# Key parts stored once, small products loaded by the group, and the sends of maxima issued by ScalarE

### What is the reference?

```python
x = x + attn_a(layernorm(x))      # 16 heads of 8, LoRA projections, causal, S = 1024
x = x + ffn(layernorm(x))         # 8 experts, top 2
x = x + attn_b(layernorm(x))      # keys and values from a latent of 32, with biases, causal
x = x + ffn(layernorm(x))

scores = einsum('bhqd,bhkd->bhqk', q, k) / sqrt(8)
attn = softmax(where(causal, scores, -inf))
ctx = einsum('bhqk,bhkd->bhqd', attn, v)
```

### What was edited?

The three key parts are stored once each (three stores a chunk instead of five); the query parts are stored one product at a time (nine stores instead of five). In DRAM the rows now lie by head, product and dimension, so the rows of a head in SBUF are ordered by product. The stacked key rows are put together when they are loaded, one DMA for each run of neighbouring parts. Large products are still loaded in two halves, small ones for a whole group. SyncE issues 24 loads a group instead of 16. ScalarE waits for its own copy of the maxima and issues the two sends of each turn on its own queue. The tile qL is laid out by slot and position.

```diff
+PLACE_OF = (lambda part: part, lambda part: PARTS - 1 - part)
+STORES = [len(LARGE) + len(SMALL), PARTS]
+KEY_RUNS = [places(products, 1) for products in (LARGE, SMALL)]
...
+def load_rows(sp, dst, dram, n, first, g, r, columns, done):
+    sp.dma_start(dst, bass.AP(dram.tensor, ((g * HG + r) * n + first) * S + columns[0],
+                              [[S, dst.shape[0]], [ROWG * n * S, SLOTS], [1, columns[1]]])).then_inc(done, 16)
...
+def load_large(sp, k, loaded, g, par, half):
+    cols = slice(half * CH, (half + 1) * CH)
+    for r in range(ROWG):
+        load_rows(sp, k["qL"][par][64 * r:64 * r + LROWS, :, cols], k["qL_dram"], LROWS, 0, g, r, (half * CH, CH),
+                  loaded["large"][half][par])
+        for product, place, n in KEY_RUNS[0]:
+            row = 64 * r + product * HD
+            load_rows(sp, k["kL"][par][row:row + n * HD, :, cols], k["k_dram"], PARTS * HD, place * HD, g, r,
+                      (half * CH, CH), loaded["large"][half][par])
...
+def load_small(sp, k, loaded, g, par):
+    for r in range(ROWG):
+        for half in range(2):
+            load_rows(sp, k["qS"][par][64 * r:64 * r + SROWS, half, :, :], k["qS_dram"], SROWS, 0, g, r, (half * CH, CH),
+                      loaded["small"][par])
+        for product, place, n in KEY_RUNS[1]:
+            row = 64 * r + product * HD
+            load_rows(sp, k["kS"][par][row:row + n * HD, :, :], k["k_dram"], PARTS * HD, place * HD, g, r, (0, S),
+                      loaded["small"][par])
...
@@ project, SyncE
-                for s, names in enumerate((("qL", "qS"), ("kL", "kS"))):
-                    sp.wait_ge(third_done, 2 * c + s + 1)
-                    for name, runs in zip(names, PLACES[s]):
-                        for row, slot, n in runs:
-                            sp.dma_start(k[name + "_dram"][seq, :, row:row + n, cols],
-                                         parts[(2 * c + s) % 4][:, slot:slot + n, :]).then_inc(stored[s][c % 2], 16)
+                sp.wait_ge(third_done, 2 * c + 1)
+                for name, products in (("qL", LARGE), ("qS", SMALL)):
+                    for product, (part, _) in enumerate(products):
+                        sp.dma_start(k[name + "_dram"][seq, :, product, :, cols],
+                                     parts[2 * c % 4][:, PLACE_OF[0](part), :]).then_inc(stored[0][c % 2], 16)
+                sp.wait_ge(third_done, 2 * c + 2)
+                for place in range(PARTS):
+                    sp.dma_start(k["k_dram"][seq, :, place, :, cols],
+                                 parts[(2 * c + 1) % 4][:, place, :]).then_inc(stored[1][c % 2], 16)
...
@@ attention, SyncE
-            def step(g, par, first, last, half_done=lambda: None):
-                sp.wait_ge(st_free, use_base(g) + use_at("turn", 1, last) + 1)
-                send(par, 1)
+            def step_and_load(g, par, first):
                 if not first:
                     results.store(sp, oT[1], g - 1, 1)
-                half_done()
                 results.store(sp, oT[0], g, 0)
-                if not last:
-                    sp.wait_ge(st_free, use_base(g) + use_at("turn", 0, last) + 1)
-                    send(1 - par, 0)
...
@@ attention, ScalarE
+            def send(par, half):
+                n = PARTS * SLOTS * 4
+                for r in range(ROWG):
+                    dst = qS[par][64 * r + MROW:64 * r + MROW + PARTS, half, :, :]
+                    act.dma_start(dst.rearrange("a s (i q) -> a (s i) q", q=P),
+                                  mrow[half][n * r:n * (r + 1), :]).then_inc(m_loaded, 16)
...
                 nc.scalar.activation(mrow[half][:], st[bank][0:MPARTS, 0, 0:P], ACT.Copy).then_inc(st_free, 1)
+                act.wait_ge(st_free, at + 1)
+                send(par, half)
...
@@ hybrid_block
-        large = {n: nc.dram_tensor(f"{n}_parts", (B, D, len(LARGE), S), BF16).ap() for n in ("qL", "kL")}
-        small = {n: nc.dram_tensor(f"{n}_parts", (B, D, len(SMALL), S), BF16).ap() for n in ("qS", "kS")}
+        part_rows = {n: nc.dram_tensor(f"{n}_parts", (B, H, rows, HD, S), BF16).ap()
+                     for n, rows in (("qL", len(LARGE)), ("qS", len(SMALL)), ("k", PARTS))}
```

More of the change, by code:

```diff
@@ L309, in add_second, with places @@
                                             op1=ALU.add).then_inc(self.added, 1)
-def places(products, side, slot_of):
+def places(products, side):
     runs = []
-    for row, parts in enumerate(products):
-        slot = slot_of(parts[side])
-        if runs and runs[-1][1] + runs[-1][2] == slot:
+    for product, parts in enumerate(products):
+        place = PLACE_OF[side](parts[side])
+        if runs and runs[-1][1] + runs[-1][2] == place:
             runs[-1][2] += 1
         else:
-            runs.append([row, slot, 1])
+            runs.append([product, place, 1])
@@ new lines @@
+STORES = [len(LARGE) + len(SMALL), PARTS]
+KEY_RUNS = [places(products, 1) for products in (LARGE, SMALL)]
+NL, NS = (ROWG * (queries + len(runs)) * 16 for queries, runs in zip((1, 2), KEY_RUNS))
+def load_rows(sp, dst, dram, n, first, g, r, columns, done):
[10 more added lines that the diff above has]
+                      (half * CH, CH), loaded["large"][half][par])
@@ L431, in _ @@
                     if b is None:
-                        nc.scalar.activation(parts[n % 4][:, SLOT_OF[s](0), :], qk_bank[n % 2][:], ACT.Copy).then_inc(first_done, 1)
+                        nc.scalar.activation(parts[n % 4][:, PLACE_OF[s](0), :], qk_bank[n % 2][:], ACT.Copy).then_inc(first_done, 1)
                     else:
-                        nc.scalar.activation(parts[n % 4][:, SLOT_OF[s](0), :], qk_bank[n % 2][:], ACT.Identity,
+                        nc.scalar.activation(parts[n % 4][:, PLACE_OF[s](0), :], qk_bank[n % 2][:], ACT.Identity,
                                              bias=b).then_inc(first_done, 1)
@@ L475, in _ @@
                     nc.vector.scalar_tensor_tensor(out=rest[n % 2][:], in0=qk_bank[n % 2][:],
-                                                   scalar=0.0 if b is None else b, in1=parts[n % 4][:, SLOT_OF[s](0), :],
+                                                   scalar=0.0 if b is None else b, in1=parts[n % 4][:, PLACE_OF[s](0), :],
                                                    op0=ALU.add, op1=ALU.subtract).then_inc(rest_done, 1)
@@ L497, in _ @@
                 pool.wait_ge(second_done, n + 1)
-                nc.gpsimd.tensor_tensor(parts[n % 4][:, SLOT_OF[n % 2](2), :], rest[n % 2][:], parts[n % 4][:, 1, :],
+                nc.gpsimd.tensor_tensor(parts[n % 4][:, PLACE_OF[n % 2](2), :], rest[n % 2][:], parts[n % 4][:, 1, :],
                                         ALU.subtract).then_inc(third_done, 1)
@@ L511, in _ @@
                     for half in range(2):
-                        load_group(nc, sp, k, loaded, 0, 0, half)
+                        load_large(sp, k, loaded, 0, 0, half)
+                    load_small(sp, k, loaded, 0, 0)
                 if adder and c + adder.buffers < N:
@@ L601, in attention @@
         pv = ps("pv", [P, CH])
-        lo_loaded, hi_loaded = loaded
+        lo_loaded, hi_loaded = loaded["large"]
+        small_loaded = loaded["small"]
         v_set = sem("v_set")
@@ L622, in _ @@
         def _(sp):
[L623 to L637, removed]
+            load_large(sp, k, loaded, 1, 1, 0)
+            load_large(sp, k, loaded, 1, 1, 1)
+            load_small(sp, k, loaded, 1, 1)
             for dst, src in later:
                 sp.dma_start(dst, src).then_inc(later_in, 16)
-            def step(g, par, first, last, half_done=lambda: None):
-                sp.wait_ge(st_free, use_base(g) + use_at("turn", 1, last) + 1)
-                send(par, 1)
+            def step_and_load(g, par, first):
                 if not first:
                     results.store(sp, oT[1], g - 1, 1)
-                half_done()
                 results.store(sp, oT[0], g, 0)
-                if not last:
-                    sp.wait_ge(st_free, use_base(g) + use_at("turn", 0, last) + 1)
-                    send(1 - par, 0)
-            def step_and_load(g, par, first):
-                step(g, par, first, False)
                 sp.wait_ge(st_ready, use_base(g) + use_at("scores", (LOW_KEYS_LAST, SLOTS - 1), False) + 1)
-                load(g + 2, par, 0)
+                load_large(sp, k, loaded, g + 2, par, 0)
                 sp.wait_ge(st_ready, use_base(g) + use_at("scores", (NU - 1, SLOTS - 1), False) + 1)
-                load(g + 2, par, 1)
+                load_large(sp, k, loaded, g + 2, par, 1)
+                load_small(sp, k, loaded, g + 2, par)
             def sums():
@@ L667, in _ @@
             step_and_load(GROUPS - 3, 1, False)
-            step(GROUPS - 2, 0, False, False)
-            step(GROUPS - 1, 1, False, True, sums)
+            results.store(sp, oT[1], GROUPS - 3, 1)
+            results.store(sp, oT[0], GROUPS - 2, 0)
+            results.store(sp, oT[1], GROUPS - 2, 1)
```

(42 more changed lines are left out.)

### What does the profiler show before the change?

One profiled execution on the slowest core, in us unless ns is written; L12 is line 12 of the kernel. 1 busy time (PEld: TensorE's weight loads), 2 busy tenths in 40 slices (PEclk: granted clock), 3 DMA queues, 4 the chain that ended last, 5 costly groups with the idle time before them and its releaser, 6 DMA issues. The chain is left out here.

```text
span 1689.2 us, 40160 instructions
## 1 busy us (share of the span) xinstructions
PE 1401.0 (83%) x12202; PEld 769.8 (46%) x12205; DVE 1139.3 (67%) x2703; ACT 866.5 (51%) x1382; POOL 638.4 (38%) x988
## 2 busy tenths in 40 slices
PE   4569999999997658889486899999999956599982
PEld 2323433433332637778333333433433326387772
DVE  7668888888883862222385888888888748622224
ACT  2307777777775013333253277777777730233333
POOL 3402322223222217777443122322322223377774
PEclk9759999999998558999755699999999975599996
DMA  4952221222213201111368122221222142011116
GB/s 147 308 202 69 70 67 62 75 61 68 69 54 105 65 13 48 50 51 50 89 215 298 36 71 67 64 73 57 75 61 68 43 106 75 10 51 51 50 50 163
DMA packets 146064, 143.86 MB, mean 85 GB/s; under 512 B 21137, under 2 KB 130897, under 8 KB 145745
## 3 DMA queue, kind: packets, MB, share of 16 engines
q1 hardware_dynamic: 135952, 123.89, 24.0%
q0 software_dynamic: 9216, 18.89, 4.0%
q10 hardware_dynamic: 832, 0.33, 0.1%
HBM read 71.47 MB, written 70.78 MB: 84 GB/s over the span
## 5 line engine op out<-in xcount | busy, mean ns | idle before, releaser
L933 DVE TENSOR_REDUCE aa_ways<-aa_ring 128x1 f32<-128x512 f32 (+2 forms) x576 | 363.0, 685 | 46.1 <-PE aa_ring L794 20.6
L933 DVE TENSOR_REDUCE ab_ways<-ab_ring 128x1 f32<-128x512 f32 (+2 forms) x576 | 363.0, 685 | 45.4 <-PE ab_ring L794 20.0
L763 ACT ACTIVATE aa_prob<-aa_st 128x1024 f32<-128x1024 f32 (+3 forms) x384 | 294.8, 808 | 85.5 <-PE aa_st L854 82.0
L763 ACT ACTIVATE ab_prob<-ab_st 128x1024 f32<-128x1024 f32 (+3 forms) x384 | 294.8, 808 | 83.6 <-PE ab_st L854 80.1
L727 POOL TENSOR_SCALAR_AFFINE_SELECT aa_prob<-aa_prob 128x512 f32<-128x512 f32 x128 | 81.2, 634 | 293.3 <-ACT aa_prob L763 293.3
L727 POOL TENSOR_SCALAR_AFFINE_SELECT ab_prob<-ab_prob 128x512 f32<-128x512 f32 x128 | 81.2, 634 | 292.6 <-ACT ab_prob L763 292.6
L872 PE MATMUL aa_pv<-aa_prob,v 128*32 128x512 f32 (+3 forms) x1536 | 156.9, 496 | 1.4 <-POOL aa_prob L727 0.9
L872 PE MATMUL ab_pv<-ab_prob,v 128*32 128x512 f32 (+3 forms) x1536 | 156.6, 496 | 1.4 <-POOL ab_prob L727 0.9
L850 PE MATMUL aa_st<-qL,kL 48*128 48x512 bf16 (+3 forms) x768 | 135.0, 330 | 6.0 <-ACT aa_mrow L747 4.1
L850 PE MATMUL ab_st<-qL,kL 48*128 48x512 bf16 (+3 forms) x768 | 134.8, 330 | 6.0 <-ACT ab_mrow L747 4.1
L854 PE MATMUL aa_st<-qS,kS 48*128 48x512 bf16 (+3 forms) x768 | 133.4, 326 | 0.0
(11 more groups left out here) (312 smaller groups left out, 2499.1 us busy)
## 6 DMA issues: line engine op xcount, KB each, us to landing
qL<-qL_parts SPq DMA_DIRECT2D x128, 96.0 KB
kL<-kL_parts SPq DMA_DIRECT2D x128, 96.0 KB
attention_rows<-aa_oT SPq DMA_DIRECT2D x32, 256.0 KB, 2.0
attention_rows<-ab_oT SPq DMA_DIRECT2D x32, 256.0 KB, 2.0
qS<-qS_parts SPq DMA_DIRECT2D x128, 48.0 KB
kS<-kS_parts SPq DMA_DIRECT2D x128, 48.0 KB
w<-in_w SPq DMA_DIRECT2D x2, 2048.0 KB, 12.0
xnT<-attention_rows SPq DMA_DIRECT2D x8, 512.0 KB, 6.2
```

What stands on the lines that cost most here:

```text
L763: nc.scalar.activation(prob[u % PBUF][:, ROWG * x:ROWG * (x + 1), 0:n], st[bank][:, :, 0:n], ACT.Exp, scale=SCALE).then_inc(st_free, 1)
L933: nc.vector.tensor_reduce(dst, src, AX.X, ALU.max).then_inc(ring_free, 1)
```

### How fast was the old version?

| | before |
|---|---|
| median of 3 runs | 1689.04 us (1687.9 to 1690.68) |
| the profiled execution: its time, its span | 1691.06 us, 1689.2 us |
| TensorE (PE) busy over the span | 1401.0 us (83%) |
| VectorE (DVE) busy | 1139.3 us (67%) |
| ScalarE (ACT) busy | 866.5 us (51%) |
| GpSimd (POOL) busy | 638.4 us (38%) |
| DMA moved | 143.86 MB |
| first projection, first store issued to last | 30.17 to 92.73 us |
| first matmul of the first attention | 95.31 us |
| PE busy in the second attention, 940 to 1336 us | 386.08 of 396 us |

### What happened to the run time?

New time over old: 1.0594, so slower.

| | before | after |
|---|---|---|
| median | 1689.86 us (4 runs, 1687.9 to 1690.92) | 1791.67 us (4 runs, 1786.78 to 1793.96) |
| ratio after / before, 95% interval | | 1.0594 (1.058 to 1.0607) |
| profiled span | 1689.2 us | 1792.2 us |
| TensorE / ScalarE busy | 1401.0 / 866.5 us | 1434.2 / 863.7 us |
| DMA moved | 143.86 MB | 131.31 MB |

The account below looks back on a forecast made before the run. The prediction took TensorE to set the pace in attention and SyncE's issuing to limit the projections as much as moving bytes. Sum: 1689 + 52 (attention) - 2 (projections) = 1739 us, range 1702 to 1762.

Parts of the forecast that it names:

- The mechanism in attention: Attention stages: two sends hold ScalarE 1.50 us, exponentials come late, and TensorE, with two score banks, starts score matmuls late.
- I take a quarter off: Attention, both layers: of at most 70 us, a quarter is swallowed by short waits of TensorE, leaving +52 us.
- the undiscounted 70 us: Attention, both layers: at most 2 x (16 x 1.4 + 15 x 0.85) = 70 us of late score matmuls.
- Twelve one-slot stores then take 6.0 us a chunk where ten took 6.8: Projections, SyncE: 0.28 us a store plus 0.22 per 128 rows; 6 us saved in eight chunks, loads take back 2 to 3.
- -2 us for both: Both projections together: fewer store-issuing microseconds, less the eight more load issues and the second layer's waits for arithmetic: -2 us.

### Why was the prediction wrong: right way, half the size?

The main cause of the measured 102 us is that ScalarE issues the two sends of each turn itself. With this edit alone on the kernel before, it took 1771.5 us, 82 us more than before; with the sends given back to SyncE, the changed kernel took 1718.5 us.

- **The mechanism in attention was right.** The prediction said that two sends hold ScalarE for about 1.5 us, as they had held SyncE, and that TensorE, with two score banks, would stop. ScalarE's issues took 1.49 us, the exponentials behind them began late, and TensorE's idle time before its large score matmuls rose from 6.0 to 35.8 us in one layer. A kernel in which ScalarE waits for its own copy, but issues nothing, took 1690.4 us against 1689.7: the issuing is the cause, not the wait.
- **Failed step: "I take a quarter off".** The prediction added up the stops of TensorE to 70 us in both layers and took a quarter off for waits that would swallow them. Hardly anything was swallowed: TensorE was already busy 25.44 us of a group's 26. By the length of a group, 25.98 us before, 27.0 us with only the `turn0` sends on ScalarE and 28.14 us after the change in groups without a fall of the clock, a stop at a `turn0` costs 1.0 us and one at a `turn1` 1.1 us, some 67 us in both layers. That the undiscounted 70 us come so near is partly luck, as the `turn0` was priced too low (0.85 us) and the `turn1` too high (1.4 us).
- **Missing term: the clock.** The prediction had no term for it. Behind a stop of 1.18 us at a `turn1`, the granted clock fell from 1.00 to 0.50, and stayed up behind an equal stop in the next group. Such falls came six times in the first attention and seven times in the second, and not in the kernel before. Groups with a fall took 29.5 us on average instead of 28.14, so thirteen falls make about 18 us. With only the `turn0` sends on ScalarE, and stops of at most 0.5 us behind the exponentials, the clock stayed at 1.00 from 240 to 456 us, and fell once, from 1378 to 1381 us, in the last group of the second layer. What decides whether it falls is not shown. Stops of about 67 us and falls of about 18 us make 85 of the 87.3 us measured in the attention stages, where 52 us were forecast.
- **Failed step: "Twelve one-slot stores then take 6.0 us a chunk where ten took 6.8".** The prediction rightly saw that SyncE's issuing matters in the first projection, and priced a one-product store at 0.28 + 0.22 = 0.50 us. On rows at one stride that price holds: with every store of the kernel before cut to one product, each took 0.49 us. But the changed kernel's rows lie by head, product and dimension, so a store's 128 rows have two strides, and each took about 0.65 us. A spare row after each head in the cut-up kernel, with the same packets and bytes moved, brought 0.65 us and 1762.8 us instead of 1719.1. Twelve stores took 7.7 us a chunk instead of 6.8 for ten (means of the last four chunks), and eight more load issues made the loads of group 0 take 9.95 instead of 7.94 us: +9.1 and +6.5 us in the two projections where -2 us for both were forecast.
- **A link that was not seen.** SyncE's 24 loads a group also delay the sends that stand behind them. With the sends back on SyncE, the changed kernel's attention stages stayed 6.3 and 5.6 us longer than before, and TensorE waited 5.8 and 4.8 us for sends in them. So the two halves of the change belong together: the first makes SyncE too busy to send in time, and the second moves the sends to an engine that can spare even less. The third of the stored bytes that was saved bought nothing. Before, the DMA engines were busy 0.97 of the time from 40 to 60 us and SyncE issued too, so there the runs do not separate moving from issuing; after, the DMA engines were busy only 0.72 of it, and the issues set the pace.

Together: 15 us from the stops, 18 from the clock, 18 from the projections and 2 unexplained make up the 53 us between the forecast 1739 and the measured 1792 us.

On SyncE's part, the Trainium skill, page "Perfetto Trace Analysis", section "What "DMA-bound" means", counts the issuing engine's sequencer as the bound where its track is solid DMA slices, and says that these slices are descriptor generation, not data movement. The changed kernel's trace agrees: SyncE issued almost without a pause through the first projection, with 199 GB/s moved between 40 and 60 us where 327 had been possible before, and the stage grew by 9.1 us. The same page, section "DMA Optimizations", says that balancing DMAs across the engines that can issue them may help where descriptor generation is the bottleneck. No run here tests that in the projections; in attention, where no send kept TensorE waiting before, the move put 1.49 us a turn onto an engine that TensorE waits for, and cost 82 us.

### What carries over to other kernels?

An issue is work for the engine that does it: price it by the rows of the same DMA on its old queue, put it into the new engine's stream, and follow what waits for the instruction behind it. Idle time in total (ScalarE had 6 us in each group of 26) did not help here, as the stream has no gap at that place and only two buffers stand between it and the busiest engine. A stop of that engine can cost its clock too. Where SyncE issues without a pause, count issues and the strides in their access patterns as well as bytes: one spare row made each store a third dearer, and a layout that saved a third of the stored bytes made the stage longer.

### What did the runs show of the hardware that was not expected?

- A store of 128 rows of 1 KB took SyncE 0.488 us from issue to issue where the rows lay at one stride in DRAM and 0.65 us where they lay at two (16 heads of 8 rows), the same in two kernels of different layout.
- Two equal stops of TensorE, 1.18 and 1.17 us, one group apart, had different ends: the granted clock fell to 0.50 for some 3 us behind the first and stayed at 1.00 behind the second.
- With only the `turn0` sends on ScalarE, the clock fell to 0.50 from 1378 to 1381 us behind stops of 0.49 and 0.26 us, which the kernel before has as well at that place with the clock at 1.00.
- A wait of ScalarE for its own activation, once for each of the 64 copies of maxima, cost nothing that could be measured (ratio 0.9991 to 1.001).
